# Routed experts: inner columns from 128 on computed with token rows stationary, then transposed

### Which function is being tuned?

```python
buf = jnp.zeros((E, CAP, D), xt.dtype).at[e, posc].add(x_pairs)    # E = 16, CAP = 256
g = jnp.einsum('ecd,eid->eci', buf, W1)                            # i = 0..351
u = jnp.einsum('ecd,eid->eci', buf, W3)
h = jax.nn.silu(g) * u
out = jnp.einsum('eci,edi->ecd', h, W2)
y_pairs = out[e, posc] * (w.reshape(-1) * valid)[:, None]
y = y_pairs.reshape(T, K, D).sum(axis=1)
```

### What was edited?

Inner block 0 (128 columns) stays as it was: weights stationary, token columns streamed. For inner columns 128 to 351 the token rows become stationary, one group of 128 at a time, and the 224 gate columns and 224 up columns are streamed together in one matmul of 448 columns. The result has tokens on partitions, so after silu and gate it is transposed (two transposes for each group of rows, of 128 and 96 inner columns), into psG[3]. ScalarE takes the high part and VectorE the low part of both blocks in one operation of 512 columns, from that bank. The down products of e - 1 are cut in two halves, with the new transposes between them. The last expert does the block 0 after the others. The lookup of the routing weights (`to_slots`), which used psG[3], goes to psY[0], and the last two shared down products (`down(NJ - 2)`, `down(NJ - 1)`) move from ahead of the expert stage into its step 0, around it.

```diff
+        REST = I_MLP - P
+        WIDTH = [P, REST - P]
+        H0 = CAP
+        def rest_cols(ap, k):
+            return ap[:, 0:2 * PC].rearrange("p (c k i) -> p c k i", c=2, k=KD)[:, :, k, P:I_MLP]
+        def rest_of(ap, a):
+            return ap[:, H0 + a * REST:H0 + (a + 1) * REST]
+        def first_at(known):
+            return 2 if known == E2 - 1 else 0
+        def rest_at(known, a):
+            return a if known == E2 - 1 else a + 1
...
@@ scalar: step
                 if more:
                     split(e + 2, 1, r)
-                silu(0)
+                    silu(first, s_sb[:, 0:CAP], psG[0][:, 0:CAP])
                 if known != 0:
                     act.wait_ge(y3_ps, e * NA - NA)
                 split(e + 1, 2, 1 - r)
-                high(0)
-                silu(1)
-                high(1)
-                if known == E2 - 1:
-                    rows3(e - 1, 1 - r, known - 1)
-                silu(2)
+                if more:
+                    high_first()
+                for a in range(NA):
+                    silu(rest[a], rest_of(s_sb, a), psG[1 + a][:, 0:REST])
                 if more:
                     gathered(e + 1)
-                high(2)
+                if known == 0:
+                    rows(NJ - 2)
+                    rows(NJ - 1)
                 if known is None or known + 3 <= E2:
                     split(e + 3, 0, 1 - r)
-                if known is None or 0 < known < E2 - 1:
-                    rows3(e - 1, 1 - r, None if known is None else known - 1)
+                if known != 0:
+                    rows3(e - 1, 1 - r, 0, last)
+                high_rest()
+                if known != 0:
+                    rows3(e - 1, 1 - r, 1, last)
...
@@ vector: step
+                def gate_rest(a):
+                    dve.wait_ge(silu3, e * NI + rest[a] + 1)
+                    if known != 0 and a == 0:
+                        dve.wait_ge(rest_gT, e)
+                    dve.tensor_tensor(rest_of(gu, a), rest_of(s_sb, a), psG[1 + a][:, REST:2 * REST],
+                                      ALU.mult).then_inc(hid3, 1)
+                def low_rest():
+                    dve.wait_ge(hid3_hi, e * 2 + 1 + more)
+                    dve.tensor_tensor(hid[:, r, 1, CAP:NI * CAP], psG[3][:, :], as_f32(hid[:, r, 0, CAP:NI * CAP]),
+                                      ALU.subtract).then_inc(hid3_lo, 1)
                 if more:
                     split(e + 2, 1, r)
-                gate(0)
-                split(e + 1, 2, 1 - r)
-                low(0)
-                gate(1)
-                low(1)
-                gate(2)
-                if more:
+                    gate_first()
+                    split(e + 1, 2, 1 - r)
+                    low_first()
+                    gate_rest(0)
+                    gate_rest(1)
                     gathered(e + 1)
-                low(2)
...
                 if known is None or known + 3 <= E2:
                     split(e + 3, 0, 1 - r)
+                low_rest()
...
@@ tensor
+            ORDER3 = (1, 2, 0)
+            def out3(e, r, a, parts, known):
+                if known is None or known >= 1:
+                    pe.wait_ge(y3_ready, (e - 1) * NA + a + 1)
+                elif a == 0:
+                    pe.wait_ge(r2_w, 1)
+                for n in parts:
+                    c = ORDER3[n]
+                    o, w = c * CAP + a * P, P if c < 2 else WIDTH[1]
+                    left = [hid[0:w, 1 - r, m, o:o + P] for m in range(2)]
+                    right = [piece(s, 2)[0:w, c * D:(c + 1) * D] for s in SLOT[r]]
+                    ins = product(psY[a][:, :], left, right, n, NI)
+                if parts[-1] == NI - 1:
+                    ins.then_inc(y3_ps, 1)
+            def rest_up(e, r, a, known):
+                if known != 0:
+                    pe.wait_ge(hid3, (e - 1) * NI + a + 2)
+                ps = psG[1 + a][:, 0:2 * REST].rearrange("p (c i) -> p c i", c=2)
+                for k in range(KD):
+                    left = [part[:, k, a * P:(a + 1) * P] for part in gl]
+                    ins = product(ps, left, [rest_cols(s, k) for s in SLOT[1 - r]], k, KD)
+                ins.then_inc(up3_ps, 1)
+            def rest_transposed(e, known):
+                pe.wait_ge(hid3, e * NI + rest_at(known, 1) + 1)
+                if known != 0:
+                    pe.wait_ge(hid3_lo, e * 2)
                 for a in range(NA):
-                    if not first:
-                        pe.wait_ge(y3_ready, (e - 1) * NA + a + 1)
-                    for c in range(NI):
+                    for c in range(2):
                         o = c * CAP + a * P
...
+                        ins = pe.transpose(psG[3][0:WIDTH[c], o:o + P],
+                                           rest_of(gu, a)[:, c * P:c * P + WIDTH[c]], ident)
+                ins.then_inc(rest_gT, 1)
 
             def step(e, r, known):
...
+                if known != E2 - 1:
+                    first_up(e, r, known)
+                rest_up(e, r, 0, known)
+                rest_up(e, r, 1, known)
+                if known != E2 - 1:
                     gathered(e + 1, 1 - r, False)
+                last = None if known is None else known - 1
                 if known == 0:
-                    to_slots(0, psG[3], q_w, r2_whot, 3 * NQ)
-                    to_slots(1, psG[3], q_w, r2_whot, 3 * NQ).then_inc(r2_wsrc, 1)
-                if known is None or 0 < known < E2 - 1:
-                    down3(e - 1, r, known == 1)
+                    down(NJ - 2)
+                    pe.wait_ge(y2_copied, NJ - 1)
+                    to_slots(0, psY[0], q_w, r2_whot, 3 * NQ)
+                    to_slots(1, psY[0], q_w, r2_whot, 3 * NQ).then_inc(r2_wsrc, 1)
+                    down(NJ - 1)
+                else:
+                    down3(e - 1, r, 0, last)
+                rest_transposed(e, known)
+                if known != 0:
+                    down3(e - 1, r, 1, last)
...
```

More of the change, by code:

```diff
@@ L260, in gated_layer @@
         up3_ps, silu3, hid3, hid3_hi, hid3_lo = (sem(n) for n in ("up3_ps", "silu3", "hid3", "hid3_hi", "hid3_lo"))
+        rest_gT = sem("rest_gT")
         y3_ps, y3_ready = sem("y3_ps"), sem("y3_ready")
@@ L680, in gathered, with rows3, silu @@
                     act.activation(gl[0][:, :, a * P:(a + 1) * P], chunks(psT[a][:, :]), ACT.Copy).then_inc(g_hi, 1)
-            def rows3(e, par, known):
-                if known == 0:
+            def rows3(e, par, a, known):
+                if known == 0 and a == 0:
                     act.wait_ge(r2_w, 1)
[L686 to L691, removed]
+                act.wait_ge(y3_ps, e * NA + a + 1)
+                if known is None or known >= 2:
+                    act.wait_ge(added[a], e * 16 - 16)
+                act.activation(y3[par][:, a, :], psY[a][:, :], ACT.Copy,
+                               scale=w_slot[:, bass.ds(e * NA + a, 1)]).then_inc(y3_ready, 1)
             def step(e, r, known):
                 more = known is None or known + 1 < E2
-                def silu(c):
+                first, rest = first_at(known), [rest_at(known, a) for a in range(NA)]
+                last = None if known is None else known - 1
+                def silu(c, dst, src):
                     act.wait_ge(up3_ps, e * NI + c + 1)
@@ L699, in silu, with high_first, high_rest @@
                         act.wait_ge(hid3, e * NI)
[L700 to L707, removed]
+                    act.activation(dst, src, ACT.Silu).then_inc(silu3, 1)
+                def high_first():
+                    act.wait_ge(hid3, e * NI + first + 1)
+                    act.activation(hid[:, r, 0, 0:CAP], gu[:, 0:CAP], ACT.Copy).then_inc(hid3_hi, 1)
+                def high_rest():
+                    act.wait_ge(rest_gT, e + 1)
+                    act.activation(hid[:, r, 0, CAP:NI * CAP], psG[3][:, :], ACT.Copy).then_inc(hid3_hi, 1)
                 if more:
                     split(e + 2, 1, r)
-                silu(0)
+                    silu(first, s_sb[:, 0:CAP], psG[0][:, 0:CAP])
                 if known != 0:
@@ L713, in step @@
                 split(e + 1, 2, 1 - r)
-                high(0)
-                silu(1)
-                high(1)
-                if known == E2 - 1:
-                    rows3(e - 1, 1 - r, known - 1)
-                silu(2)
+                if more:
+                    high_first()
+                for a in range(NA):
+                    silu(rest[a], rest_of(s_sb, a), psG[1 + a][:, 0:REST])
                 if more:
                     gathered(e + 1)
-                high(2)
+                if known == 0:
+                    rows(NJ - 2)
+                    rows(NJ - 1)
                 if known is None or known + 3 <= E2:
                     split(e + 3, 0, 1 - r)
-                if known is None or 0 < known < E2 - 1:
-                    rows3(e - 1, 1 - r, None if known is None else known - 1)
+                if known != 0:
```

(87 more changed lines are left out.)

### What did one profiled run look like?

How to read it: one execution, slowest core, us unless ns; L and a number is a source line. 1 busy time by engine, 2 the same in 40 slices (tenths; PEclk the granted TensorE clock), 3 DMA queues, 4 the chain that set the end, 5 groups by cost and what they waited for, 6 DMA issues and landing times.

```text
span 508.4 us, 8404 instructions
## 1 busy us (share of the span) xinstructions
PE 469.7 (92%) x2816; PEld 408.0 (80%) x2816; DVE 333.4 (66%) x723; ACT 261.1 (51%) x393; POOL 209.5 (41%) x175
## 2 busy tenths in 40 slices
PE   1889999999999479989999999999999999999990
PEld 1468887888888368868888999999999999999980
DVE  5768989989978243387658866666666666666420
ACT  4754445455543134362425666666666666666430
POOL 0613444554236705343276344433444344443222
PEclk9999999999999969999999999999999999999996
DMA  8728554775456603261459988898888888886543
GB/s 292 258 71 295 162 163 142 238 247 189 167 181 217 198 2 130 76 77 27 63 150 190 294 260 255 259 268 253 257 252 263 230 240 240 244 252 169 103 60 41
DMA packets 29165, 95.04 MB, mean 187 GB/s; under 512 B 4816, under 2 KB 5328, under 8 KB 28624
## 3 DMA queue, kind: packets, MB, share of 16 engines
q0 software_dynamic: 17040, 43.66, 35.5%
q1 hardware_dynamic: 11808, 50.98, 28.6%
q10 hardware_dynamic: 288, 0.01, 0.0%
HBM read 67.50 MB, written 28.70 MB: 189 GB/s over the span
## 4 chain that ended last, share of the span: by engine, by line
PE 80%; DVE 8%; issue 4%; DMA 2%; ACT 2%; POOL 1%; another core or an unknown queue 1%; POOLq 0%; DVEq 0%; ACTq 0%
PE psG L1194 46%; PE psY L1194 27%; PE psT L1199 6%; DMA front<-in_x,idx 1%; DVE stats L869 1%; DMA tok_i<-in_ids 1%; DVE xh_sb L842 1%; POOL logit_rows L429 1%; ACT arena L592 1%; DVE gu L858 1%; DVE arena L851 0%; DVE arena L847 0%; DVE stats L876 0%; DVE big L795 0%
## 5 line engine op out<-in xcount | busy, mean ns | idle before, releaser
L1194 PE MATMUL psY<-arena 128*128 (+1 forms) x372 | 91.7, 397 | 0.0
L1194 PE MATMUL psG<-bl,slot 128*128 128x256 f32 (+1 forms) x648 | 88.7, 296 | 0.4 <-issue 0.4
L1194 PEld LDWEIGHTS psG<-bl,slot 128*128 128x128 f32 x648 | 83.5, 191 | 4.0 <-issue 0.7
L1194 PEld LDWEIGHTS psY<-arena 128*128 128x128 f32 x372 | 68.0, 188 | 13.5
L476 POOL DMA_INDIRECT ht<-out,idx x32 | 32.2, 1008 | 94.6 <-PE psT L1199 74.6
L1194 PEld LDWEIGHTS psG<-bl,arena 128*128 128x128 f32 x576 | 70.2, 192 | 0.6
L1194 PE MATMUL psG<-bl,arena 128*128 128x256 f32 x576 | 70.4, 283 | 0.0
L1194 PE MATMUL psY<-slot,arena 128*128 128x512 f32 x240 | 59.0, 394 | 2.0 <-ACT xh_sb L632 2.0
L987 DVE TENSOR_TENSOR slot<-raw,slot 128x1536 fp32r<-128x1536 f32 x25 | 43.9, 1758 | 25.4 <-ACT slot L588 23.3
L1194 PE MATMUL psG<-arena 128*128 x228 | 57.3, 400 | 0.6 <-DVE arena L851 0.6
L987 DVE TENSOR_TENSOR arena<-raw,arena 128x1536 fp32r<-128x1536 f32 x24 | 42.1, 1757 | 19.8 <-ACT arena L588 19.3
(11 more groups left out here) (208 smaller groups left out, 689.7 us busy)
## 6 DMA issues: line engine op xcount, KB each, us to landing
raw<-in_w SPq DMA_DIRECT2D x51, 768.0 KB
padded<-xh_sb SPq DMA_DIRECT2D x19, 256.0 KB
raw<-in_ctx_t SPq DMA_DIRECT2D x2, 1024.0 KB, 8.7
ht<-in_ctx_t SPq DMA_DIRECT2D x1, 1024.0 KB, 11.7
xh_sb<-in_ctx_t SPq DMA_DIRECT2D x1, 1024.0 KB
out<-log_sb SPq DMA_DIRECT2D x4, 256.0 KB
ht<-out,idx POOLq DMA_INDIRECT x32
xb<-in_x,idx POOLq DMA_INDIRECT x19
```

The costliest lines, as they stand in the source:

```text
L1194: ins = pe.matmul(ps, left[a], right[b], start=n == 0 and m == 0, stop=n == total - 1 and m == 2)
```

### What were the times without the change?

| | us |
|---|---|
| median of three runs | 510.86 |
| the profiled execution | 510.25 |
| its span | 508.4 |
| PE busy | 469.7 (92%) |
| DVE busy | 333.4 (66%) |
| ACT busy | 261.1 (51%) |
| POOL busy | 209.5 (41%) |

### What was expected?

TensorE was taken to bound the expert stage. A net gain of 0.37 us for each of 16 experts and about 1 us lost once gave 510.9 - 5.9 + 1.0 = 506.0 us; predicted 505.8 us, range 503.0 to 509.5.

### Did it help?

The kernel now needs 0.81% more time.

| | before | after |
|---|---|---|
| median, us | 510.81 (10 runs, 510.01 to 512.06) | 515.11 (10 runs, 514.17 to 516.14) |
| ratio | 1 | 1.0081, 95% interval 1.0067 to 1.0094 |
| the profiled execution, us | 510.25 | 513.53 |
| its span, us | 508.4 | 511.7 |
| PE busy, us | 469.7 | 464.0 |

The kernel became 4.3 us slower, although TensorE is busy for 5.7 us less.

The account below looks back on a forecast made before the run.

Parts of the forecast that it names:

- TensorE is the bound, and pitch times count gives the products: Expert stage: TensorE runs without idle time; one expert's up products go from 8.64 to 7.77 us, 0.87 us less.
- The four added transposes: In each expert, four more transposes add 0.40 us, and going to transposes and back a second time 0.1 us.
- No wait of the new transposes for silu and gate: Each expert: the silu and gate chain lies under about 2.9 us of TensorE work, so no stall.
- The way to a slower kernel that the forecast named: Transposes wait 0.5 us per expert for ScalarE or VectorE weight splits: 8 us, about 514 us; chance of slower 0.09.
- The tail is unchanged: End of the expert stage: the last first-block products are followed by the same 18 down products, so no change.
- About 1 us lost once: Start of the expert stage: the weight lookup waits for a copy of 0.69 us plus handovers, about 1 us.

### Why was the prediction wrong?

The forecast was 505.8 us and faster (its sum gave 506.0); the kernel took 515.11 us against 510.81 before, 0.81% slower. The main cause of the measured outcome is a wait of 7.37 us on TensorE for the gathered rows of expert 2, together with 1.46 us that its lowered clock cost right after, brought about by moving the last two shared down products behind the first up products of the expert stage. With these two products and their copies put back ahead of the stage, the new expert products kept, the kernel took 502.98 us against 510.11 before. With their move alone, in the kernel before, it took 519.35 us.

Point by point:

- **TensorE is the bound, and pitch times count gives the products.** This held. 448 columns took 204 ns, as interpolated from 120 ns at 256 and 232 ns at 512. The up products of an expert went from 8.64 to 7.76 us; 7.77 was forecast.
- **The four added transposes, 0.40 us and 0.1 us for the change to and fro.** They took 0.35 us, and the down products, now cut in two halves, 4.34 us against 4.17. Together 0.52 us, as allowed for. One expert takes 13.24 us instead of 13.6, and over the whole stage of 16 experts the products gained 6.0 us; 5.9 was forecast.
- **No wait of the new transposes for silu and gate.** This held in the steady part: from 320 to 480 us TensorE was busy for 160.00 of 160 us. The way to a slower kernel that the forecast named, ScalarE or VectorE holding the transposes up in every expert, did not happen.
- **The tail is unchanged.** The last 18 down products still begin directly after the first-block products of the last expert (495.15 after 492.28, 24 products at 120 ns), so this held.
- **"About 1 us lost once" at the start of the stage.** This is the step that failed: once, at the start, 9.6 us were lost and not 1. It counted only what TensorE itself would wait for, the copy out of the PSUM bank that the weight lookup uses, and that came to 0.78 us, near the forecast. It left out who else waits for the moved products. The GpSimd queue runs in program order, sends all outputs of the shared expert, waits for them to land, and then gathers for experts 2 to 4. The last output was copied by ScalarE at 288.09 us instead of 276.90, its send went out at 289.05, it landed near 294, and the gather, issued at 294.88, landed 8.7 us later. The rows were needed at 296.25. The gather had been issued 12.6 us ahead of its use before (284.47 against 297.08). Its landing before isn't recorded; by an estimate with the 8.7 us seen after the change, 3.9 us were left to give. The move delayed the gather by 10.4 us, and the rows were asked for 0.8 us sooner: 10.4 + 0.8 - 3.9 is 7.3 us, the wait that was seen.

That the path is this queue and not TensorE's order was shown by issuing the gather of expert 2 ahead of the two late sends, with TensorE's order left as changed: 503.74 us in place of 515.11, without the long wait. The same edit in the kernel before made no difference that can be told (509.34 against 510.11 us, ratio interval 0.9977 to 1.0004).

So the net is: 6.0 us gained, 9.6 us lost (7.37, 1.46 and 0.78), less 0.4 us of small waits that vanished; the expert stage, from the transposes of expert 0's rows to the start of the last down products, is 3.2 us longer in the traces (229.43 against 226.25) and the measured median 4.3 us. The trace of the changed kernel is of its fastest execution, 513.53 us, which is 3.3 us over the 510.25 of the kernel before, about as much as the stage. The further microsecond lies in its other executions: all that took over 514.25 us show a mean granted clock of 0.968 to 0.971, against 0.973 in the profiled one. They have no trace, so what they lost isn't shown.

The order of these waits is partly needed. The Trainium skill, page "DMA: Bandwidth & Descriptors", Rules for kernel authors, says that an accumulating DMA beside another write of the same bytes can lose one of them, and to wait for the earlier DMA's semaphore. The expert results are added to the same output rows as the shared ones, so the wait ahead of those adds stays; no run here tried to take it away. The gather of expert 2, though, stood behind it only by its place in the queue: it could go in front of the two late sends. For the gathers of experts 3 and 4 that wasn't tried.

### What carries over to other kernels?

When a piece of work moves later on the busiest engine, follow each of its outputs to all their readers, the queues of other engines above all, and ask what stands behind that reader in its program order. A queue that idles much can still carry the critical chain: take the slack of its next item (time of need less time of issue less time to land) and compare it with the delay. Price a TensorE stall with the slower clock behind it, here 1.46 us on top of 7.37; and where a change joins a gain in every expert with a reordering done once, time the two apart.

### What did the runs show of the hardware?

- The gather of two groups of 128 rows took 8.7 us from the first issue to landing while weights were loading (DMA share 0.90 in that window), though GpSimd was busy with each of the two for only 1 to 2.2 us.
- The transposes follow the granted clock: eight took 0.79 us at a granted clock of 1.00 and 1.63 us at 0.50, after the stall.
- The down products (512 columns) took 232 ns each in an unbroken group of 18 and, counted up to the start of the next group, 240 to 242 ns in groups of nine.
